# Last batch's projection and router chain reordered, second scatter's transfers issued back to back

**Trace summary.** One profiled execution on the slowest core, in us unless ns is written; L12 is line 12 of the kernel. 1 busy time (PEld: TensorE's weight loads), 2 busy tenths in 40 slices (PEclk: granted clock), 3 DMA queues, 4 the chain that ended last, 5 costly groups with the idle time before them and its releaser, 6 DMA issues.

```text
span 600.1 us, 8119 instructions
## 1 busy us (share of the span) xinstructions
PE 483.9 (81%) x2788; PEld 267.8 (45%) x2788; DVE 384.3 (64%) x1104; ACT 228.9 (38%) x418; POOL 161.0 (27%) x200
## 2 busy tenths in 40 slices
PE   4766685899889979987998899799779788885930
PEld 2333352454354535544563555355355345554620
DVE  3518679657748565776668486555877426772784
ACT  1241440464283246417432742364143242343400
POOL 4210602300413230224304131303406650034531
PEclk9977997899999999999999999899989899997965
DMA  7400000000011003000300020021061341013213
GB/s 207 148 1 1 1 1 2 2 1 1 3 34 40 1 4 73 1 3 1 72 2 3 3 69 2 3 49 25 2 187 40 104 93 52 10 54 92 63 52 88
DMA packets 19094, 23.82 MB, mean 40 GB/s; under 512 B 2630, under 2 KB 15374, under 8 KB 18158
## 3 DMA queue, kind: packets, MB, share of 16 engines
q1 hardware_dynamic: 15308, 18.19, 11.2%
q0 software_dynamic: 1648, 4.07, 2.5%
q10 hardware_dynamic: 2098, 1.05, 0.6%
HBM read 16.71 MB, written 6.28 MB: 38 GB/s over the span
## 4 chain that ended last, share of the span: by engine, by line
PE 53%; DVE 18%; ACT 10%; issue 9%; DMA 5%; POOL 4%; ACTq 1%; POOLq 0%; DVEq 0%; SPq 0%
PE ps_r L923 6%; ACT pt L1686 6%; PE ps_st L888 5%; PE ps_r L711 4%; PE ps_r L797 4%; PE ps_r L658 4%; PE ps_r L950 4%; DVE rmax L1187 3%; DVE rmax_a L1187 3%; PE ps_st L877 3%; PE ps_r L939 3%; PE ps_r L781 3%; POOL qkr L551 2%; PE ps_st L1087 2%; DMA oT<-inv_dram 2%
## 5 line engine op out<-in xcount | busy, mean ns | idle before, releaser
L551 POOL TENSOR_TENSOR qkr<-qkr,prod 128x512 f32<-128x512 f32 (+1 forms) x48 | 52.2, 1093 | 208.7 <-DVE prod L1303 207.6
L1187 DVE TENSOR_REDUCE rmax_a<-ps_r 128x2 f32<-128x512 f32 (+1 forms) x96 | 61.7, 685 | 26.2 <-PE ps_r L781 25.6
L658 PE MATMUL ps_r<-cbt 128*128 128x256 bf16 (+1 forms) x192 | 63.0, 328 | 5.0 <-DVE rmax_a L1187 2.4
L1187 DVE TENSOR_REDUCE rmax<-ps_r 128x2 f32<-128x512 f32 (+1 forms) x96 | 61.5, 683 | 4.8 <-PE ps_r L902 4.5
L588 POOL TENSOR_TENSOR oT<-pvb,oT 128x1024 f32<-128x1024 f32 x14 | 32.8, 2364 | 108.0 <-DMA oT<-inv_dram 108.0
L1695 ACT ACTIVATE pt<-ps_st 128x1024 f32<-128x1024 f32 x48 | 47.2, 1022 | 36.1 <-PE ps_st L888 36.1
L923 PE MATMUL ps_r<-pt,vb 128*64 128x512 f32 x192 | 48.9, 617 | 4.9 <-ACT pt L1695 3.2
L1686 ACT ACTIVATE pt<-ps_st 128x1024 f32<-128x1024 f32 x48 | 46.5, 1022 | 13.4 <-PE ps_st L696 13.1
L950 PE MATMUL ps_r<-wqkv,xT_b 128*128 128x512 f32 x96 | 47.2, 631 | 3.2 <-DVE rmax_a L1187 3.2
L781 PE MATMUL ps_r<-kq_a 128*128 128x512 f32 x96 | 46.6, 544 | 0.0
L1315 DVE TENSOR_TENSOR qbuf<-ps_r,qbuf 128x512 fp32r<-128x512 f32 x32 | 20.7, 686 | 34.3 <-ACT qbuf L1770 34.3
(11 more groups left out here) (238 smaller groups left out, 910.7 us busy)
## 6 DMA issues: line engine op xcount, KB each, us to landing
oT<-inv_dram SPq DMA_DIRECT2D x14, 512.0 KB, 6.3
xs_dram<-pvb SPq DMA_DIRECT2D x1, 2048.0 KB
pt<-in_L_ffn_w SPq DMA_DIRECT2D x2, 1024.0 KB, 7.7
ys_dram<-qkr SPq DMA_DIRECT2D x14, 128.0 KB, 1.8
qkr<-xs_dram POOLq DMA_DIRECT2D x4, 256.0 KB, 3.8
x_all<-in_L_attn_x ACTq DMA_DIRECT2D x1, 896.0 KB, 6.7
pvb<-xs_dram POOLq DMA_DIRECT2D x3, 256.0 KB, 3.6
out<-x_all SPq DMA_DIRECT2D x1, 640.0 KB, 3.8
```

The costliest lines, as they stand in the source:

```text
L551: nc.gpsimd.tensor_tensor(part, part, prod[:, (3 * t + i) % 2, 0:w], ALU.add).then_inc(add_in, 1)
L658: nc.tensor.matmul(o[:, :, P * (i >= 4):], ident_b, qmask.unsqueeze(1).broadcast_to([P, heads, P]), start=True, stop=False, skip_group_che ...
L1187: nc.vector.tensor_reduce(heads_of(i), ps_r[:, b, :].rearrange("p (h k) -> p h k", h=4 if i < 4 else 2), AX.X, ALU.max).then_inc(free[b], 1)
```

**Timings so far.**

| what | value |
|---|---|
| time, median of 3 runs | 603.54 us (603.06 to 603.59) |
| profiled execution: its own time, its span | 601.87 us, 600.1 us |
| busy share of the span | PE 81%, DVE 64%, ACT 38%, POOL 27% |
| chain that ended last, by engine | PE 53%, DVE 18%, ACT 10%, issue 9%, DMA 5%, POOL 4% |
| granted TensorE clock, mean | 0.941 of full speed |

**Computes.**

```python
x = layernorm(x + attn(x))                      # block 1
h = x + attention(rmsnorm(x, g1))               # block 2
out = layernorm(h + moe(rmsnorm(h, g2)))

def moe(x):
    logits = xf @ router_w + router_b
    vals, idx = top_k(logits, 2);  scores = softmax(vals)
    pos = cumsum(cumsum(one_hot(idx), 0), 1)    # over all 2048 tokens, in order
    emask = one_hot(idx) * (pos < 256)
    m = max over the two choices of the admitted expert
    y = gelu((xf @ w2[m]) * (xf @ w1[m])) @ w3[m]
    slot = where(admitted, y, xf)
    return sum(slot * scores)
```

**Change tried.** Three things change in the last step and after it. The divided attention values of batch 7 get a place of their own (`oT_last`, in the projection weights and a values buffer that are no longer used) and a semaphore of their own, so they no longer wait for batch 6's projection to read `oT`. On TensorE both output projections stand after batch 7's weights and values; on VectorE and ScalarE the divisions, the residuals, the norms and the router work are moved accordingly, and batch 7's inverse root uses ScalarE's estimate and one Newton step instead of a bit estimate and three. The router work of `BETWEEN` moves to earlier groups. And in the second scatter no transfer waits for an earlier one. The diff, cut:

```diff
@@ -82,10 +82,11 @@
 FIRST = -AHEAD["PA"]
 ROUTED = [NB - 2, NB]
 IN_STEP = {NB - 2: {"bv0": [(NB - 2, "bv0"), (NB - 2, "cnt0")], "sm0": [(NB - 2, "sm0"), (NB - 2, "rk0")]},
-           NB - 1: {"sm0": [(NB - 1, "ws00"), (NB - 1, "ws01")], "bv3": [], "xfT": [], "lg": [],
-                    "sm1": [(NB, "xg0"), (NB - 1, "ws10"), (NB - 1, "ws11"), (NB - 1, "bv3")]}}
-BETWEEN = {(0, 0): [(NB - 1, "xfT")], (0, 1): [(NB, "bo0"), (NB, "bo1")], (1, 0): [(NB - 1, "lg")],
-           (2, 0): [(NB, "xfT")], (3, 0): [(NB, "lg")], (4, 0): [(NB, "cnt1")], (5, 0): [(NB, "rk1")]}
+           NB - 1: {"sm0": [(NB - 1, "ws00"), (NB - 1, "ws01")], "bv3": [], "bo0": [], "bo1": [], "xfT": [], "lg": [],
+                    "sm1": [(NB, "xg0"), (NB - 1, "ws10"), (NB - 1, "ws11"), (NB - 1, "bv3"),
+                            (NB - 1, "bo0"), (NB - 1, "bo1"), (NB, "bo0"), (NB, "bo1")]}}
+BETWEEN = {(0, 0): [(NB - 1, "xfT")], (0, 1): [(NB - 1, "lg")], (1, 0): [(NB, "xfT")], (1, 1): [(NB, "lg")],
+           (2, 1): [(NB, "cnt1")], (3, 1): [(NB, "rk1")]}
 
 
 def stages(step):
@@ -309,6 +310,9 @@
         asb = prod[:, :, :].rearrange("p a (t n) -> p a t n", t=2)
         sums = sb("sums", [2 * H, P])
         oT = sb("oT", [P, HKV // 2, NT, G, P])
+        flat_w = wqkv[:, :]
+        oT_last = [[x.rearrange("p (g c) -> p g c", g=G) for x in y]
+                   for y in ((flat_w[:, 0:512], flat_w[:, 512:1024]), (flat_w[:, 1024:1536], pvs[:, 1, :]))]
         y = sb("y", [P, NT, C])
         stat = sb("stat", [P, NT, 6])
         mv = sb("mv", [P, NT, 2])
@@ -393,7 +397,7 @@
         i_dma = sem("i_dma")
         b_dma = sem("b_dma")
         inv_in = sem("inv_in")
-        oT_in = sem("oT_in")
+        oT_in, last_in = sem("oT_in"), sem("last_in")
         chain_a, chain_p, chain_t = sem("chain_a"), sem("chain_p"), sem("chain_t")
         var_a, var_p, var_t = sem("var_a"), sem("var_p"), sem("var_t")
         ln_a, ln_p, ln_t = sem("ln_a"), sem("ln_p"), sem("ln_t")
@@ -555,7 +559,7 @@
                 pool.wait_ge(sc_in, i + 1)
                 pool.wait_ge(z_dma, 48)
                 for k in range(lo, hi):
-                    if k > 1:
+                    if 1 < k < PASSES[0][1]:
                         pool.wait_ge(sc_dma[k % 2], 16 * (k // 2))
                     nc.gpsimd.indirect_dma_start(xs_dram[:, :], bass.IndirectOffsetOnAxis(sidx[:, k:k + 1], 0),
                                                  src[:, k - lo, :], None).then_inc(sc_dma[k % 2], 16)
@@ -791,10 +795,13 @@
 
                 for t in range(NT):
                     o = fill(s, f"bo{t}")
-                    if t == 0:
+                    if t == 0 and s < NB:
                         pe.wait_ge(oT_in, 1 + s)
+                    if t == 0 and s == NB:
+                        pe.wait_ge(last_in, 1)
                     for j in range(H // 2):
-                        mm = nc.tensor.matmul(o[:, 0:C], oT[:, j % 2, t, j // 2, :], wob[:, j, :],
+                        of = oT[:, j % 2, t, j // 2, :] if s < NB else oT_last[j % 2][t][:, j // 2, :]
+                        mm = nc.tensor.matmul(o[:, 0:C], of, wob[:, j, :],
                                               start=j == 0, stop=j == H // 2 - 1)
                     mm.then_inc(full, 1)
 
@@ -1006,7 +1013,7 @@
                 if "PB" in on:
                     pe.wait_ge(xn_in, s + AHEAD["PB"] + 1)
                     turn_x(s, "bx", xn)
-                if "TB" in on:
+                if "TB" in on and s < NB - 1:
                     project_out(s)
                 maxima_a(s, 8, 10)
                 maxima(s, 6, 8)
@@ -1017,6 +1024,8 @@
                     find_experts(0)
                     weights(s, 1)
                     values(s, 3)
+                    project_out(s)
+                    project_out(NB)
                 else:
                     values(s, 3)
                     weights(s, 1)
@@ -1115,8 +1124,6 @@
                         counts(1)
                     if name == "rk1":
                         ranks(1)
-                    if name == "bo0":
-                        project_out(at)
                     if name == "xfT":
                         turn_tokens(at)
                     if name == "lg":
@@ -1343,6 +1350,7 @@
                     admit(0)
                 if s == NB - 1:
                     invert_weights(s, 0)
+                    divide_values(s, 0)
                 maxima_a(s, 2, 4)
                 if "TA" in on:
                     residual_a(s)
@@ -1365,6 +1373,9 @@
                                                              g1b[:, :], ALU.mult, ALU.mult)
                     ins.then_inc(xn_in, 1)
                 maxima_a(s, 6, 8)
+                if s == NB - 1:
+                    invert_weights(s, 1)
+                    divide_values(s, 1)
                 if "TB" in on:
                     residual(s, m)
                     mean_square(y, root_t, chain_t, CHAIN_B * m, var_t)
@@ -1390,9 +1401,6 @@
                     rotate_a(s)
                 if "PB" in on:
                     split(s, 0)
-                if s == NB - 1:
-                    divide_values(s, 0)
-                    invert_weights(s, 1)
                 if "TB" in on and s < NB - 1:
                     take_logits(s, m)
                 if "PB" in on:
@@ -1421,16 +1429,14 @@
 
             def divide_values(s, t):
 
-                if t == 0:
-                    filled(dve, s, "bo1")
                 emptied(dve, s, ("bv1", "bv3")[t])
                 for k in range(HKV // 2):
-                    ins = TT(oT[:, k, t], pvb[s % 2][:, k, t, :].rearrange("p (g c) -> p g c", g=G),
+                    ins = TT(oT_last[k][t], pvb[s % 2][:, k, t, :].rearrange("p (g c) -> p g c", g=G),
                              smb[:, k, :].rearrange("p (g c) -> p g c", g=G), ALU.mult)
                 if t == 0:
                     link(ins)
                 else:
-                    ins.then_inc(oT_in, 1)
+                    ins.then_inc(last_in, 1)
 
             def residual(s, m):
 
@@ -1615,23 +1621,13 @@
             def between(n, half):
 
                 if (n, half) == (0, 1):
-                    residual(NB, NB - 1)
-                    mean_square(y, root_t, chain_t, CHAIN_B * (NB - 1), var_t)
-                if (n, half) == (1, 0):
                     take_logits(NB - 1, NB - 2)
-                    dve.wait_ge(var_t, NB)
-                    newton_root(root_t.v[:, :], root_t.a[:, :], root_t.r[:, :])
-                    dve.wait_ge(xfa_in, NB - 1)
-                    for t in range(NT):
-                        ins = V.scalar_tensor_tensor(xf[:, t, :], y[:, t, :], root_t.r[:, t:t + 1], g2b[:, :],
-                                                     ALU.mult, ALU.mult)
-                    ins.then_inc(xf_in, 1)
-                if (n, half) == (3, 0):
+                if (n, half) == (1, 1):
                     take_logits(NB, NB - 1)
                     first_choices(1)
-                if (n, half) == (4, 0):
+                if (n, half) == (2, 1):
                     admit(1)
-                if (n, half) == (5, 0):
+                if (n, half) == (3, 1):
                     slots(1)
                 if (n, half) == (8, 1):
                     shares(*PASSES[1], 2)
@@ -1647,7 +1643,16 @@
                 if (n, half) == (15, 1):
                     add_outputs(1)
 
-            divide_values(NB - 1, 1)
+            dve.wait_ge(xf_in, NB - 1)
+            residual(NB, NB - 1)
+            mean_square(y, root_t, chain_t, CHAIN_B * (NB - 1), var_t)
+            dve.wait_ge(r0_t, NB)
+            newton(root_t, chain_t, CHAIN_B * (NB - 1) + 2)
+            dve.wait_ge(xfa_in, NB - 1)
+            filled(dve, NB - 1, "xfT")
+            for t in range(NT):
+                ins = V.scalar_tensor_tensor(xf[:, t, :], y[:, t, :], root_t.r[:, t:t + 1], g2b[:, :], ALU.mult, ALU.mult)
+            ins.then_inc(xf_in, 1)
             for n, (i, g) in enumerate(GROUPS):
                 gate(n, g)
                 between(n, 0)
@@ -1807,11 +1812,14 @@
                 if "PB" in on:
                     turned_x(s, "bx", xT_b)
                 exp(s, 5)
-                if "TB" in on:
+                if "TB" in on and s < NB - 1:
                     inverse_root(root_t, var_t, ln_t, r0_t, m + 1)
                 if s == NB - 1:
                     take_slots(0, GROUPS[0][1])
                 take_values(s, 3)
+                if s == NB - 1:
+                    inverse_root(root_t, var_t, ln_t, r0_t, NB - 1)
+                    inverse_root(root_t, var_t, ln_t, r0_t, NB)
                 take_weights(s, 1)
                 neg_max_a(s, 1)
                 if "PA" in on:
@@ -1873,13 +1881,11 @@
             nc.scalar.preload_act_table_set("gelu_and_others")
             for n, (i, g) in enumerate(GROUPS):
                 copy(n, g)
-                if n == 0:
-                    turned_tokens(NB - 1)
+                if n < 2:
+                    turned_tokens(NB - 1 + n)
```

(2 more changed lines are left out.)

**Predicted.** The prediction took one chain, from the last batch's attention to the load of sorted rows, to bound the kernel. Gains of 3.4 (projections), 2.2 (to the logits) and 0.7 us (scatter) summed to 6.3: 597.0 us, range 594.0 to 600.5.

**Outcome.** The edit saved 1.3% of the run time.

The changed kernel took 594.91 us (median of 4 runs, 594.53 to 596.38) against 603.3 us (602.23 to 603.59): the ratio is 0.9872, with a 95% interval of 0.985 to 0.9893, so 8.4 us faster. The profiled executions stand 7.5 us apart in their spans (600.1 and 592.6 us).

What follows compares the result with a forecast made beforehand.

Steps and rivals of the forecast that it cites:

- What bounds the stage: Last step and second pass: one chain from the last batch's attention to the sorted rows' load, TensorE idle 6.67 us.
- 5.6 to the list: Second pass: the index list was to be ready 5.6 us earlier, from 3.4 and 2.2 us.
- the wait would nearly vanish: TensorE's wait for sorted rows nearly disappears, as the first pass's own work would end about 540.4 too.
- The second projection ends 3.4 us earlier: Last step, TensorE: the second output projection ends near 506.4 instead of 509.8, 3.4 us gained.
- one interleaved group: Between second projection and logits copy: one expert group leaves, with the longer root, taking 11.2 us to 9.
- Moving the first projection out of the way: Last step, TensorE: the other batch's projection (3.8 us) no longer precedes the last batch's weights and values.
- The stretch from the projection to the logits: From the second projection's end to the copy of the logits: 11.2 us was to become 9, another 2.2.
- from the logits to the list nothing: From logits to index list: 10.8 us, the same choices, counts and ranks stay, so no gain.
- The scatter gives 0.7 us: Second scatter without waits between transfers: 1.3 us at most, counted as 0.7 since close transfers may land later.
- The way to the other side: Expert groups keep old spacing, their late start reaches the second pass: time about 605 us; chance of slower 0.09.

**Why the prediction was right in its sum and wrong in its cause.**

The kernel became 8.4 us faster where 6.3 were forecast. **The main cause is that the last two batches' router work stands about one and a half turns of the expert groups earlier** (a turn is the stretch from one group's first matmuls to the next group's; batch 7's logits at the end of group 1's turn instead of early in group 3's, counts and ranks at the end of the turns of groups 2 and 3 instead of early in those of groups 4 and 5). With the scatter's waits away in all four, the kernel took 0.9884 of the time before with the router work moved alone (0.9848 to 0.9919), 1.0026 with the early projections alone (0.9999 to 1.0053), 0.9999 with neither (0.9975 to 1.0024) and 0.9872 with both (0.985 to 0.9893). With the router work moved alone TensorE waited 1.10 us for the sorted rows instead of 6.67.

The rows of the traces, one execution each, give it a smaller part. Counted from the start of batch 7's last exponentials, the second index list was written at 40.2 us with neither move, 40.7 with the early projections alone, 36.9 with the router work moved alone and 33.8 with both: about half of the gain there needs the two together. The execution with the router work alone also reached those exponentials 1.4 us sooner than the kernel before, with the same code up to there, so of its 6.8 us shorter span 1.4 are not from the move. The early projections came with a place of their own for batch 7's values and a shorter root; these were not tried apart.

- *What bounds the stage: TensorE idles for a chain that ends in the index list, the scatter and the load.* Right. The restart came 8.2 us earlier in the traces, counted from batch 7's last exponentials (6.3 forecast: 5.6 to the list, which became 6.7, and 0.7 in the scatter, which became 1.3). The forecast that the wait would nearly vanish was right too: 1.03 us are left.
- *The second projection ends 3.4 us earlier and that much is gained.* This is the step that failed. It did end 3.8 us earlier, but with only the projections early, the scatter's waits away and the router work in its old groups, the list came at 40.7 us after the last exponentials, as before (40.5), and the kernel took 602.45 us against 602.31 (ratio 1.0026, 0.9999 to 1.0053). An engine that works in a fixed order reaches a piece of work when its turn comes; making its input early only moves the wait. The early projections put group 0 4.2 us later, and the groups were back at their old times by group 3 (26.6 us against 26.5). That the total came near all the same is luck: what the forecast gives to the projections comes only once the router work's turns are earlier, and these turns it prices only as "one interleaved group" within the 2.2 us of the next stretch.
- *Moving the first projection out of the way brings the second one forward.* Wrong in its mechanism. TensorE's work up to there is nearly the same in either order. With the first projection back in its old place and the second still ahead of group 0, the second ended 2.1 us sooner than before, because before it stood behind group 0, and 1.7 us later than in the kernel after, because it then waited 2.19 us for VectorE's divisions, which the first one otherwise covers.
- *The stretch from the projection to the logits shrinks by 2.2 us, from the logits to the list nothing.* The sizes were near: 11.2 to 8.7 us, and 10.8 to 10.4. But they hold only because the turns moved: with the old turns the logits were copied at 29.9 us, as before (29.7). Given the early turns, the early projections are worth 3.1 us more at the list (36.9 to 33.8 us after the last exponentials): without them TensorE waits 2.43 us for the long root, and the matmuls behind it lose 1.6 us at a lower clock (0.55 of full speed granted).
- *The scatter gives 0.7 us.* Mis-sized: the last of the six transfers started 1.3 us sooner after the first, and the load followed it as fast as before (start 2.77 us after the last transfer's, 2.76 before), so nothing was lost to later landings in this trace. The waits are also a risk: put back into the changed kernel, one of them lasted 2.46 us behind a landing of 4.25 us, and the restart came 3.0 us later. What the waits cost in the timed runs stays open (0.9917 against 0.9872 with overlapping intervals, 0.9999 alone). The Trainium skill, page "DMA: Bandwidth & Descriptors", section "Anatomy of one DMA — SWDGE (gpsimd) path", says that the fixed cost of such a transfer, about 2 us, is mostly the wait for its completion. The trace before fits, with 2.2 to 3.6 us from the start of a transfer to its landing for 0.96 to 1.09 us of GpSimd's time; what part of the rest is completion no row tells.
- *The way to the other side, the late start of the groups passing through.* It did not happen: group 0 started 4.2 us later, yet the first pass was done at 537.3 us where it ended at 540.0. One of the two projections (3.8 us) no longer stands in it, and the waits of TensorE that the timeline lists in it shrank from 5.6 to 2.8 us: 1.97 us for the divisions, 0.82 for the root, and 0.75 and 1.48 behind VectorE are gone, and 2.17 for ScalarE's copy of turned tokens has come. With the old router places the early projections left the time where it was before (ratio 1.0026).

What the sum did not have is the part behind the restart. From there to the end it was 53.4 us before and is 54.3 after. At the restart itself the load no longer ends last, ScalarE's two table loads do (it takes another table of functions for one exponential, and the old one back). Before, the same two loads ended at 542.05, while TensorE stood idle. The chain of waits of the kernel after (start, length, what):

```profile
536.46 1.28 ACT L1890
537.75 0.21 ACT ru L1854
537.97 0.85 ACT L1892
538.83 0.44 issue
539.27 0.38 ACT prod L1871
539.65 0.29 ACT xT_b L1860
539.94 0.14 issue
540.08 1.98 PE ps_st L1096 x4
```

TensorE has turned the first sorted tokens at 538.8 us, has other matmuls until 539.7 and then waits 0.35 us for ScalarE to copy them. This is not where the 0.8 us are lost, for the next group starts 5.61 us after the restart instead of 5.79. They are lost at the gathers: ten that bring back the first pass's outputs and still wait for one another took 13.6 us from the first start to the last instead of 12.9, and the very last gather landed 4.17 us after its start instead of 3.56:

```profile
587.48 3.56 DMA pt<-ys_dram,gidx
```

in the kernel before, and after

```profile
579.42 4.17 DMA pt<-ys_dram,gidx
```

Over the traces of all seven kernels the stretch from the restart to the end lies between 53.1 and 56.0 us, so these 0.8 us cannot be put down to the change.

**What to carry to other kernels.**

Where engines work in a fixed order and late work is fitted between other pieces, the gain is counted in turns: ask at which turn each consumer stands, and move the turn together with its input. Here an input 3.8 us earlier with the same turn was worth nothing (ratio 1.0026), and an earlier turn with the old input gave 0.9884 of the time before; in the traces the earlier list took both moves for about half of its gain. A chain that waits for each transfer of several can stand behind one slow landing (2.46 us in one execution), so giving independent transfers their own room and waiting once at the end is the safer order; what it is worth in time was not settled here.

**What the runs showed of the hardware that was not expected.**

TensorE's granted clock fell behind two short waits, and the next group paid for it on top of the waits. With the router work early and the projections late, TensorE had waited 1.98 and then 2.43 us (ending at 504.81 and 513.26), and the four matmuls after them took 3.52 us instead of 1.96. Over these matmuls alone (514.90 to 518.40) the granted clock was 0.55 of full speed, so nearly all of the time at the lower of its two levels, and it was 1.00 from 496 to 513 us and from 518.40 to 530. With the first projection back in its old place there were waits of 2.19 and 2.13 us (ending at 502.49 and 510.58), the next group's four matmuls took 3.55 us and the granted clock over them was 0.53. In the kernel after there is one such wait, of 2.17 us, and the clock stayed at 1.00:

```profile
510.16 0.36 PE L821 MATMUL ps_r<-rw,xfT 128*128 128x8 f32 x2 [2.17 <-ACT xfT L1785]
...
510.65 1.96 PE L1096 MATMUL ps_st<-pt,xT_b 128*128 x4
```

That it takes two waits rather than one is what these traces suggest; no run varied the waits alone. The window view (length, then busy time of PE, PEld, DVE, ACT, POOL, granted clock, DMA share, GB/s) of the run with the router work early and the projections late:

```profile
510.00:520.00 10.00, 7.57 (x39) 4.65 (x39) 7.71 (x34) 3.05 (x7) 0.00 (x0) 0.83 0.01 2
```

and of the stretch around the load of the sorted rows, in the kernel before:

```profile
540.00:545.00 5.00, 0.00 (x0) 0.00 (x0) 1.02 (x2) 2.40 (x4) 2.89 (x5) 0.81 0.24 61
545.00:550.00 5.00, 3.34 (x12) 2.83 (x13) 0.84 (x4) 0.69 (x2) 1.21 (x2) 0.50 0.50 163
```

The same view of the kernel after:

```profile
540.00:545.00 5.00, 4.39 (x19) 2.64 (x20) 3.85 (x14) 1.92 (x4) 2.18 (x6) 1.00 0.16 50
545.00:550.00 5.00, 4.40 (x21) 2.42 (x20) 2.75 (x9) 2.21 (x4) 0.20 (x1) 1.00 0.14 39
```

Before, TensorE came back from 6.67 us of idle at half its clock (1.2 of 2.4 GHz), and the eight and four matmuls behind the load took 1.92 and 2.44 us; after, with 1.03 us of idle, the clock stayed full and they took 1.12 and 1.98. The Trainium skill, page "TensorE: Matmul & The Clock Gate", section "Part 1: The HAM clock gate", says that the clock is halved while the engine is idle and that activity releases it; the rows agree, with 0.50 granted in the 5 us in which TensorE came back before, 1.00 in the 5 us behind them, and 1.00 throughout after. The full clock brought little here all the same: the next group's first matmuls start 5.61 us after the restart instead of 5.79, since 0.35 us of waiting for ScalarE's copy and 0.53 us that the profile calls issue (most likely the load of the expert numbers) came to stand in front of them.
